# End state of the first half of a linear recurrence from powers of a, with a second copy of B multiplied on VectorE

### What does this kernel compute?

```python
a = -softplus(A_diag)
bu = einsum('bld,nd->lbn', u, Bmat)
x_t = a * x_{t-1} + bu_t                 # scan over 4096 steps, x_0 from h0
y = einsum('bln,on->blo', xs, Cmat) + einsum('bld,od->blo', u, Dmat)
x = layernorm(u + layernorm(gelu(y)) * gamma + beta)
# then: x = layernorm(x + ffn(x)), dense SiLU part and experts by top-k of 64 x 64 keys
```

### What does the change do?

The state at the end of the first half is written as a sum: for state n it is a_n^2048 h0_n plus the sum over steps t of a_n^(2047-t) times (B u_t)_n. The new kernel forms V[n, d] = sum over t of a_n^(2047-t) u[t, d] on TensorE, with the powers of a as stationary operand (16 tiles of 128 steps, 8 blocks of states, 2 halves of d), then multiplies V by B in its natural layout and sums over d on VectorE, into `hsum`. The powers are exp(k ln|a|), formed by ScalarE from a row of A that is broadcast to all partitions, with the sign put on by VectorE. The own half still needs the transposed B. 22 matmuls on zeros stand at the beginning.

```diff
+WARM = 22
+RAW = 3
+U_PIECES = [(0, 3, 4), (0, 4, 6), (0, 6, 8), (0, 8, 12), (0, 12, 16), (1, 0, 8), (1, 8, 16)]
...
-    u_pre = dt("u_pre", [NCH, 128, KC * CH], F32, "ExternalInput")
+    u_pre = dt("u_pre", [2, 128, NT * 512], F32, "ExternalInput")
+    arow = dt("arow", [1, D], F32, "ExternalInput")
+    kcol = dt("kcol", [128, NT + 1], F32, "ExternalInput")
...
-    bmt = dt("bmt", [KC, 128, D], F32, "ExternalInput")
+    bmt = dt("bmt", [2, 128, KC * 512], F32, "ExternalInput")
+    bnat = dt("bnat", [2, 128, KC * 512], F32, "ExternalInput")
...
     def sync_all(sp):
-        sp.dma_start(b_raw, bmt[0]).then_inc(s_braw, 16)
+        sp.dma_start(kcol_sb, kcol).then_inc(s_kcol, 16)
+        sp.dma_start(lna[:, 0:512], arow[:, 0:512].to_broadcast([128, 512])).then_inc(s_arow[0], 16)
+        sp.dma_start(lna[:, 512:1024], arow[:, 512:1024].to_broadcast([128, 512])).then_inc(s_arow[1], 16)
+        sp.dma_start(u_raw[2], u_pre[0][:, 1024:1536]).then_inc(s_raw[2], 16)
...
-        sp.wait_ge(s_bu, blk(2, KC - 1))
+        sp.wait_ge(s_v, 10)
         sp.dma_start(gam, grow.to_broadcast([128, D])).then_inc(s_gb, 16)
         sp.dma_start(bet, brow.to_broadcast([128, D])).then_inc(s_gb, 16)
+        sp.wait_ge(s_bu, 1)
...
     def pool_all(g):
-        for k in range(1, 4):
-            load_pair(g, 0, k, s_u0)
-        for n in range(1, 4):
-            load_bmt(g, n)
-        for k in range(4):
-            load_pair(g, 1, k, s_u1)
-        for n in range(4, KC):
-            load_bmt(g, n)
-        for i in range(2, NCH + 1):
-            load_uT(g, i)
+        for i in range(5):
+            load_upre(g, i)
+        load_bnat(g, 0)
+        load_upre(g, 5)
+        load_upre(g, 6)
+        load_bnat(g, 1)
+        load_uT(g, 0)
+        load_bmt(g, 0)
+        load_bmt(g, 1)
         g.dma_start(dmt_s, dmt).then_inc(s_dmt, 16)
         g.dma_start(cmt_s, cmt).then_inc(s_cmt, 16)
-        load_uT(g, NCH + 1)
+        load_uT(g, 1)
         g.dma_start(wq_s, wq).then_inc(s_wq, 16)
...
+    def pe_v_part(t, g, b, j):
+        m = t.matmul(ps[b][:], pw[j][:, b * 128:(b + 1) * 128], upre[g][:, j * 512:(j + 1) * 512],
+                     start=(j == 0), stop=(j == NT - 1))
...
+    def pe_v(t):
+        for j in range(NT - 4):
+            if j < RAW:
+                t.wait_ge(s_ucast, j + 1)
...
+            for nh in range(2):
+                t.wait_ge(s_pw, 2 * j + nh + 1)
+                for b in range(4 * nh, 4 * nh + 4):
+                    pe_v_part(t, 0, b, j)
+        t.wait_ge(s_upre[4], 16)
+        t.wait_ge(s_pw, 2 * NT)
+        for b in range(8):
+            for j in range(NT - 4, NT):
+                pe_v_part(t, 0, b, j)
+        for b in range(8):
+            t.wait_ge(s_em, b + 1)
+            for j in range(NT):
...
+                pe_v_part(t, 1, b, j)
...
     def tensor_all(t):
-        pe_bu_first(t)
-        for g in range(2, NCH):
-            for n in range(KC):
-                t.wait_ge(s_scan, blk(g, n) - 8)
-                pe_bu(t, g, n, block_bank(g, n))
+        pe_warm(t)
+        pe_v(t)
         for n in range(KC):
             pe_own_bu(t, 0, n)
...
+    def act_pw(sc, j, h):
...
+        sc.activation(pw[j][:, h * 512:(h + 1) * 512], lna[:, h * 512:(h + 1) * 512], AF.Exp,
+                      scale=kcol_sb[:, j:j + 1]).then_inc(s_pexp, 1)
...
+    def dve_pw(v, j, h):
...
+        v.tensor_scalar(a, a, PTOP, kcol_sb[:, NT:NT + 1], ALU.min, ALU.mult).then_inc(s_pw, 1)
...
+    def dve_e(v, g, b):
...
+        v.scalar_tensor_tensor(ejunk[k % 2], ps[b][:], 1.0, bnat_s[g][:, b * 512:(b + 1) * 512], ALU.mult, ALU.mult,
+                               accum_out=hsum[:, k:k + 1]).then_inc(s_em, 1)
```

More of the change, by code:

```diff
@@ L31 @@
 LN_TOP = float(np.log(65000.0))
+PTOP = 1e34
+WARM = 22
+RAW = 3
+U_PIECES = [(0, 3, 4), (0, 4, 6), (0, 6, 8), (0, 8, 12), (0, 12, 16), (1, 0, 8), (1, 8, 16)]
 def build_nc():
@@ L80, in build_nc @@
     wq_s = at(56, 4 * D, BF16)
-    b_raw, u_raw = at(64, D, F32), at(68, 2 * CH, F32)
+    upre = [at(16 * h, NT * 512, BF16) for h in range(2)]
+    pw = [at(176 + 2 * j if j < NT - 1 else 32, D, BF16) for j in range(NT)]
+    bnat_s = [at(64 + 8 * h, KC * 512, BF16) for h in range(2)]
+    hsum = at(34, 2 * KC, F32)
+    ejunk = [at(38 + 2 * h, 512, BF16) for h in range(2)]
+    lna = at(42, D, F32)
+    u_raw = [at(46 + 2 * i, 512, F32) for i in range(RAW)]
+    zeros = at(160, 640, BF16)
+    kcol_sb, lnc, ones = at(55, NT + 1, F32), at(55.25, KC, F32), at(55.5, 1, BF16)
     keys_s = at(52, 512, BF16)
     x1T = [at(128, 4 * D, BF16), at(154, 4 * D, BF16)]
-    u_first = [at(8 * g, KC * CH, BF16) for g in range(NCH)]
-    u_slot = [at(136, KC * CH, BF16), at(144, KC * CH, BF16), at(128, KC * CH, BF16)]
-    uT = u_first + [u_slot[1], u_slot[0], u_slot[2], u_slot[1]]
+    uT = [at(kb, KC * CH, BF16) for kb in (144, 136, 128, 144)]
     xs = [at(152 + 8 * i, KC * CH, BF16) for i in range(2)]
@@ L133, in build_nc @@
     s_vec, s_gb, s_id, s_wq, s_keys = sem("s_vec"), sem("s_gb"), sem("s_id"), sem("s_wq"), sem("s_keys")
[L135 to L138, removed]
+    s_bmt = [sem("s_bmt%d" % i) for i in range(2)]
+    s_kcol, s_zero, s_ones = sem("s_kcol"), sem("s_zero"), sem("s_ones")
+    s_arow = [sem("s_arow%d" % i) for i in range(2)]
+    s_raw = [sem("s_raw%d" % i) for i in range(RAW)]
+    s_ucast = sem("s_ucast")
+    s_upre = [sem("s_upre%d" % i) for i in range(len(U_PIECES))]
+    s_lna, s_pexp, s_pw = sem("s_lna"), sem("s_pexp"), sem("s_pw")
+    s_v, s_em, s_hpre = sem("s_v"), sem("s_em"), sem("s_hpre")
+    s_bnat = [sem("s_bnat%d" % i) for i in range(2)]
+    s_apow = sem("s_apow")
     s_cmt, s_dmt = sem("s_cmt"), sem("s_dmt")
-    s_uT = [sem("s_uT%d" % g) for g in range(2 * NCH)]
+    s_uT = [sem("s_uT%d" % c) for c in range(NCH)]
     s_utk, s_softplus = sem("s_utk"), sem("s_softplus")
@@ L173, in build_nc, with blk @@
     half = lambda w, h: w[:, h * KC * 512:(h + 1) * KC * 512]
[L176 to L183, removed]
+    def blk(c, n):
+        return c * KC + n + 1
     def fold_parts(i):
@@ L303, in load_xy, with load_uT, load_bmt, load_bnat @@
         sp.dma_start(xy[q % 3], xy_h[(q // 4 % NCH) * 4 + q % 4]).then_inc(s_xy[q % 3], 16)
[L305 to L313, removed]
+    def load_uT(g, c):
+        g.dma_start(uT[c], u_own[c]).then_inc(s_uT[c], 16)
+    def load_bmt(g, h):
+        g.dma_start(bmt_s[:, h * KC * 512:(h + 1) * KC * 512], bmt[h]).then_inc(s_bmt[h], 16)
+    def load_bnat(g, h):
+        g.dma_start(bnat_s[h], bnat[h]).then_inc(s_bnat[h], 16)
+    def load_upre(g, i):
+        h, lo, hi = U_PIECES[i]
+        g.dma_start(upre[h][:, lo * 512:hi * 512], u_pre[h][:, lo * 512:hi * 512]).then_inc(s_upre[i], 16)
     def load_slice(g, dst, src, r, h, k, sems):
@@ L343, in pool_all @@
         g.dma_start(id_b[:], identm).then_inc(s_id, 16)
-        load_uT(g, NCH + 2)
-        g.wait_ge(s_u0[0], 1)
+        load_uT(g, 2)
+        g.wait_ge(s_em, 16)
         for h in range(2):
@@ L354, in pool_all @@
                 g.wait_ge(s_y, 4)
-                load_uT(g, NCH + 3)
+                load_uT(g, 3)
             if i == 12:
-                g.wait_ge(s_bu, blk(7, KC - 1))
+                g.wait_ge(s_bu, blk(3, KC - 1))
                 load_up_slices(g, 0, 4)
@@ L449, in pool_small2 @@
         g.tensor_scalar(s[:, 7:8], s[:, 10:11], s[:, 6:7], -1.0, ALU.mult, ALU.mult).then_inc(s_small2, 1)
[L452 to L479, removed]
-                t.wait_ge(s_scan, blk(g, n) - 8)
-                for kc in range(KC):
-                    pe_bu_part(t, g, n, kc)
@@ L484, in pe_bu, with pe_warm @@
[L484 to L489, removed]
+    bmt_blk = lambda kc, n: bmt_s[:, kc // 4 * KC * 512 + n * 512 + kc % 4 * 128: kc // 4 * KC * 512 + n * 512 + (kc % 4 + 1) * 128]
+    def pe_warm(t):
+        t.wait_ge(s_zero, 1)
+        for k in range(WARM):
+            t.matmul(ps[7][:], zeros[:, 0:128], zeros[:, 128:640], start=True, stop=True)
@@ new lines, in pe_v_part @@
+    def pe_v_part(t, g, b, j):
+        m = t.matmul(ps[b][:], pw[j][:, b * 128:(b + 1) * 128], upre[g][:, j * 512:(j + 1) * 512],
+                     start=(j == 0), stop=(j == NT - 1))
+        if j == NT - 1:
+            m.then_inc(s_v, 1)
+    def pe_v(t):
+        for j in range(NT - 4):
+            if j < RAW:
+                t.wait_ge(s_ucast, j + 1)
+            else:
+                for i in range(5):
+                    if U_PIECES[i][1] == j:
+                        t.wait_ge(s_upre[i], 16)
+            for nh in range(2):
[10 more added lines that the diff above has]
+            for j in range(NT):
+                if b == 0 and j % 8 == 0:
+                    t.wait_ge(s_upre[5 + j // 8], 16)
+                pe_v_part(t, 1, b, j)
@@ L491, in build_nc @@
     own_bank = lambda c, n: ps[n] if c == 0 else ps[n % 2]
     def pe_own_bu(t, c, n):
-        t.wait_ge(s_scan, blk(NCH + c, n) - (8 if c == 0 else 2))
-        pe_bu(t, NCH + c, n, own_bank(c, n))
```

(141 more changed lines are left out.)

### What did one profiled run look like?

The page is one execution under the profiler, slowest core; times in us unless marked ns, Lnnn a source line. Parts: engine busy times, 40 slices in busy tenths (PEclk is TensorE's granted clock), DMA queues, the critical chain, the costliest instruction groups (busy, mean ns, idle before and its releaser), DMA issues.

```text
span 1179.9 us, 16278 instructions; the slowest of 8 cores (1173.8 to 1179.9 us)
## 1 busy us (share of the span) xinstructions
PE 1145.6 (97%) x5346; PEld 522.1 (44%) x5440; DVE 997.3 (85%) x1034; ACT 585.0 (50%) x630; POOL 237.3 (20%) x348
## 2 busy tenths in 40 slices
PE   4999999999999999999999999999999999999997
PEld 1444444444444444444444444444444444444443
DVE  2775589989999999999999797978879797979774
ACT  0002577798675464535344343525352435658572
POOL 5001333257100001130000111100000130737350
PEclk9999999999999999999999999999999999999999
DMA  9999232267942217887132558913136696233123
GB/s 145 170 180 169 76 106 73 90 156 197 183 109 45 81 36 135 159 131 148 36 89 63 101 101 121 202 32 81 36 83 97 125 151 127 54 90 99 45 90 116
DMA packets 117874, 127.60 MB, mean 108 GB/s; under 512 B 73120, under 2 KB 73248, under 8 KB 116640
## 3 DMA queue, kind: packets, MB, share of 16 engines
q0 software_dynamic: 23472, 54.18, 27.7%
q1 hardware_dynamic: 94032, 71.60, 24.1%
q10 hardware_dynamic: 288, 0.79, 0.2%
HBM read 141.90 MB, written 16.78 MB: 134 GB/s over the span
## 4 chain that ended last, share of the span: by engine, by line
PE 92%; ACT 3%; issue 2%; DMA 1%; POOL 1%; DVE 1%; ACTq 0%; DVEq 0%; POOLq 0%
PE ps L613 19%; PE ps L609 19%; PE ps L590 18%; PE ps L574 18%; PE ps L488 7%; PE ps L517 4%; PE ps L510 3%; PE ps L456 2%; PE ps L558 2%; DMA arena<-bmt 1%; PE ps L544 0%; ACT arena L829 0%; ACT arena L821 0%; ACT L790 0%; ACT L833 0%
## 5 line engine op out<-in xcount | busy, mean ns | idle before, releaser
L853 ACT ACTIVATE arena<-arena 128x4096 bf16<-128x4096 bf16 x64 | 231.4, 3615 | 219.5 <-DVE arena L1228 219.5
L609 PE MATMUL ps<-arena 128*128 128x512 bf16 x992 | 239.4, 379 | 2.8 <-ACT arena L861 1.2
L613 PE MATMUL ps<-arena 128*128 128x512 bf16 x1018 | 241.4, 379 | 0.3
L574 PE MATMUL ps<-arena 128*128 128x512 bf16 x993 | 223.6, 379 | 3.2 <-ACT arena L849 1.2
L590 PE MATMUL ps<-arena 128*128 128x512 bf16 x1024 | 226.2, 379 | 0.4 <-ACT arena L861 0.4
L574 PEld LDWEIGHTS ps<-arena 128*128 128x128 bf16 x1024 | 99.5, 98 | 125.4 <-issue 7.6
L609 PEld LDWEIGHTS ps<-arena 128*128 128x128 bf16 x1024 | 100.1, 98 | 122.0 <-issue 1.6
L590 PEld LDWEIGHTS ps<-arena 128*128 128x128 bf16 x1024 | 100.2, 98 | 121.2 <-issue 0.9
L613 PEld LDWEIGHTS ps<-arena 128*128 128x128 bf16 x1024 | 100.2, 98 | 120.8
L1213 DVE TENSOR_TENSOR arena<-arena 128x4096 bf16<-128x4096 bf16 x64 | 146.4, 2287 | 2.8 <-DVE arena L1204 0.5
L1228 DVE TENSOR_TENSOR arena<-arena 128x4096 bf16<-128x4096 bf16 x64 | 146.4, 2287 | 2.5
(11 more groups left out here) (100 smaller groups left out, 882.0 us busy)
## 6 DMA issues: line engine op xcount, KB each, us to landing
arena<-x1t_h SPq DMA_DIRECT2D x16, 1024.0 KB, 6.1
arena<-xy_h SPq DMA_DIRECT2D x64, 256.0 KB, 2.9
arena<-det POOLq DMA_DIRECT2D x32, 256.0 KB, 5.7
arena<-u_tok SPq DMA_DIRECT2D x16, 512.0 KB, 3.8
arena<-wupt POOLq DMA_DIRECT2D x32, 256.0 KB, 7.6
arena<-wdnt POOLq DMA_DIRECT2D x32, 256.0 KB, 9.0
arena<-uem POOLq DMA_DIRECT2D x32, 256.0 KB, 13.5
out<-arena POOLq DMA_DIRECT2D x10, 512.0 KB, 3.0
```

The lines of the kernel that those rows point to most:

```text
L574: m = t.matmul(ps[h][:], x1T[n % 2][:, tt * D + kc * 128: tt * D + (kc + 1) * 128], half(wg, h)[:, kc * 512:(kc + 1) * 512], start=(kc == ...
L609: t.matmul(bank[:], hs_block(n, ic)[:, tt * 128:(tt + 1) * 128], half(wd, h)[:, ic * 512:(ic + 1) * 512], start=(ic == 0), stop=False)
L613: m = t.matmul(bank[:], sT[(4 * n + tt) % 6][:, ec * 128:(ec + 1) * 128], half(we, h)[:, ec * 512:(ec + 1) * 512], start=False, stop=(ec = ...
L853: sc.activation(mw[q % 2], mw[q % 2], AF.Silu, scale=1.0 / XS).then_inc(s_silu, 1)
```

### How long did it take before?

| what | value |
|---|---|
| median of 3 runs | 1180.67 us (1180.11 to 1181.37) |
| profiled execution, time of its slowest core | 1179.9 us span (cores 1173.8 to 1179.9 us) |
| PE (TensorE) busy | 1145.6 us, 97% |
| DVE (VectorE) busy | 997.3 us, 85% |
| ACT (ScalarE) busy | 585.0 us, 50% |
| chain that ended last | PE 92%, ACT 3%, issue 2%, DMA 1% |
| granted TensorE clock, mean per core | 0.997 to 0.999 |

### What happened to the run time?

Slower: a run takes 1.2% more time than it did.

The changed kernel takes 1195.32 us (median of 4 runs, 1194.31 to 1195.89) against 1181.02 us for the kernel before, timed beside it: a ratio of 1.0117, 95% interval 1.0102 to 1.0132. It is 14.3 us slower. The profiled execution has a span of 1192.9 us on core 6, the core of the profile before, too; that is 13.0 us more.

What follows compares the result with a forecast made beforehand. It took TensorE and the loads as both nearly full for 93 us, TensorE binding afterwards. Added bytes cost 15.1 us, TensorE goes on 13.9 us later, larger transfers may save about 1 us: 1180.7 + 13 = 1193.5 us, range 1184 to 1199.5 us.

Steps and rivals of the forecast that it cites:

- TensorE and the loads were both full: First 93 us: TensorE gapless from 19.9 us, DMA engines busy to about 90 us; second own chunk lands about 91.9 us.
- The price of the added bytes, 15.1 us: Ahead of C: 2.23 MB at 6.3 us per MB in the casting queue plus 0.26 MB at 3.7 elsewhere.
- the landings forecast there, 98 and 107 us: Before the own half's products: C lands near 98 us, the second own chunk of u near 107 us.
- The about 1 us set aside for larger transfers: In the first loads: larger transfers for B and u may save about 1 us.
- 1180.7 + 13: Whole kernel: the time before plus the expected slowdown, written as 1193.5 us.
- TensorE could begin its real work some 5 us sooner and reach C at about 87 us: Kernel start: TensorE can begin real work some 5 us sooner and could reach C at about 87 us.
- TensorE waits for C and for the chunk: At C and the second own chunk: TensorE waits for both loads and goes on 13.9 us later than before.
- the forecast picture: Before the own half's products: TensorE, able to reach C at about 87 us, waits for C and the second chunk.
- nothing is won back behind it: After the second own chunk: the kernel is bound by TensorE, so none of the 13.9 us delay is recovered.
- The way to the other side: First stretch: added B is absorbed, TensorE runs gapless from 15 us, giving about 1176 us; chance of faster 0.14.

### Why was the prediction right in its time, and where its account missed?

The main cause of the measured 14.3 us: the change brings two delays, side by side, that end at nearly the same time, and each is enough by itself for nearly all of the 14.3 us. First, 2.2 MB more in a casting queue that was already full, so that C lands at 95.8 instead of 82.5 us and the second own chunk of u at 103.7 instead of 91.8 us on the slowest core. Second, a new dependence of TensorE on ScalarE, which makes the powers of a and stopped for 15.7 us on a 512-byte load. Moving ScalarE's wait behind the powers gave 1196.5 us; dropping the load of the second B gave 1193.8 us; both together gave 1182.7 us. Here 1195.3 us is the changed kernel and 1180.8 to 1181.0 us the kernel before. The 1.8 us that both edits leave arise before C too, and no run took them apart.

- **That TensorE and the loads were both full, with the second own chunk landing hardly before its use: right.** On the slowest core the chunk landed at 91.8 us and was used at 93.1 us, on all eight cores 0.1 to 2.9 us before its use. With 2 MB of idle loads added to the kernel before, and nothing else, the time rose from 1180.8 to 1194.7 us.
- **The price of the added bytes, 15.1 us: right on the average of the cores.** Averaged over them C came 15.4 us later and the chunk 14.8 us later. On the slowest core, from which the forecast was read, it was 13.3 and 11.8 us: the landings forecast there, 98 and 107 us, were 95.8 and 103.7 us. The about 1 us set aside for larger transfers is a term that no run shows by itself, and the averages leave no room for it. (1180.7 + 13 is 1193.7 and not 1193.5 us, which changes nothing.)
- **That TensorE could begin its real work some 5 us sooner and reach C at about 87 us: wrong, and this is the step that failed.** The old start was read on the slowest core, where TensorE worked without a gap from 19.9 us; on six of the eight cores it did so from 15.1 to 16.8 us, so there was hardly anything to gain. And the old start waited mainly for loads, while the new one waits for the row of a (ScalarE begins on it at 9.7 us), then for three functions, a bound and the powers themselves. Even with both delays gone TensorE reached C at 90.6 us on the slowest core, against 91.4 us before, and on the average of the cores at 89.5 against 87.8 us, which is later.
- **That TensorE waits for C and for the chunk: half right in the changed kernel.** No core waited for C. Six of the eight waited 0.6 to 3.1 us for the chunk. The slowest core waited for neither: it stood for 12.3 us, from 26 to 38 us, for the fifth tile of powers, because ScalarE's program had the wait for four small loads in the middle of the powers. The other cores stood there as well, for 6.4 to 10.3 us. The prediction costed TensorE, the scans and the bytes, but never asked who makes the stationary operand and what that engine waits for. When that wait was moved away, the forecast picture appeared on all cores: 9.1 us for C and 2.5 us for the chunk on the slowest.
- **That nothing is won back behind it: right.** The shift of the product with C, 13.2 us, is that of the spans, 13.0 us.
- **The way to the other side, that the added B is absorbed: ruled out** by the run with 2 MB added to the kernel before.

That the time came out within 2 us of the forecast is in part luck. The loads alone would have given about this time, as forecast (1196.5 us with ScalarE's wait out of the way), and on six cores they did end last. On the slowest core another delay, which nobody had forecast, ended 2.6 us behind the loads and hid them.

On why a load of 512 bytes takes 27.9 us: it stands in another queue than the casts, and the 16 DMA engines are full in every slice of that stretch; in the kernel before, the same load took 14.1 us. The Trainium skill, page "DMA: Bandwidth & Descriptors", section "Queues, rings and completion order", says that each engine goes round between its queues packet by packet, finishing a whole packet of one before it turns to the next. By that rule each tiny packet of such a load can have to wait for a full packet of the casting queue. The traces agree in direction (22.7 to 27.9 us on the slowest cores of the kernels with large first casts, 14.1 us before, where the first casts were smaller), but no run isolates it, and the loads ahead of it in its own queue differ too: 0.8 MB in the changed kernel, 0.5 MB before.

### What carries over to other kernels?

When a change makes an engine feed the bottleneck, read that engine's program for waits in the middle of the feed, and put waits for things that are needed late behind it. When a stretch is full on two sides, price added bytes by the share and the MB of their queue and compare the landing with the use; taking away the one wait that the trace shows may only uncover the other. Look at all cores before naming the delay: here the slowest core showed no wait for the late load, and six others did. And test such causes alone and together: here neither edit alone gave anything of note, and both gave 12.7 us.

### What did the runs show of the hardware?

- A standstill costs more than its length. With ScalarE's wait moved away, TensorE stood for 9.1 us, and its granted clock was 0.50 (1.2 GHz) from 95 to about 110 us: eight matmuls of 512 columns took 3.57 us, against 1.73 us at the full clock. So that kernel used the chunk 1.5 us sooner than the changed one and still ended 1.2 us later (medians). In the changed kernel itself the restart after the 12.3 us standstill cost about 2.3 us more, an estimate from 296 matmuls that took 66.2 us and would take 63.9 us at 216 ns each. The Trainium skill, page "TensorE: Matmul & The Clock Gate", section "Wait — 56ns, not 53.3ns?", gives 426.7 ns from start to start at 1.2 GHz and 215.7 ns at 2.4 GHz for this width; the 1.73 us for eight agree with the second (216 ns each). The 3.57 us agree with the first: the weight loads of that group begin 0.42 to 0.43 us apart, and the last matmul by itself takes 0.58 us.
- The 22 matmuls on zeros at the start of the changed kernel ended at 8.5 us, the last 14 of them at the spacing of the full clock. The first real matmuls began at 13.73 us, and the granted clock was 0.70 in 10 to 15 us and 0.50 in 15 to 20 us. So the wait for the first powers had already lost the clock.
- A load of 512 bytes took 14.1 us in the kernel before and 27.9 us in the changed one, while all DMA engines were busy. Small does not mean quick there.
